# A two-layer decoder kernel on one core: order of the last block of the first experts, masks of the second self-attention, and the sum of four tables at the end

**Profile.** How to read it: one execution, slowest core, us unless ns; L and a number is a source line. 1 busy time by engine, 2 the same in 40 slices (tenths; PEclk the granted TensorE clock), 3 DMA queues, 4 the chain that set the end, 5 groups by cost and what they waited for, 6 DMA issues and landing times.

```text
span 1361.3 us, 22946 instructions
## 1 busy us (share of the span) xinstructions
PE 1196.1 (88%) x7487; PEld 760.2 (56%) x7487; DVE 868.7 (64%) x2150; ACT 609.6 (45%) x1522; POOL 425.9 (31%) x569
## 2 busy tenths in 40 slices
PE   7687999899976968979999999999979991899995
PEld 3454665566853427646668436665336661555554
DVE  1587887755279896566663887756876644355552
ACT  1246777688182110246730016750237732566650
POOL 2162774554100001335540004440064424122232
PEclk9899999999978988989997999999989995899998
DMA  8064998000011000210012000000061035232215
GB/s 306 8 208 138 324 324 263 17 1 1 1 32 46 1 0 1 78 63 1 2 42 91 1 0 1 1 1 1 0 236 46 1 129 218 78 88 84 82 51 163
DMA packets 61171, 106.51 MB, mean 78 GB/s; under 512 B 5312, under 2 KB 49856, under 8 KB 57792
## 3 DMA queue, kind: packets, MB, share of 16 engines
q1 hardware_dynamic: 57216, 94.29, 20.7%
q0 software_dynamic: 3840, 10.75, 2.2%
HBM read 57.44 MB, written 47.59 MB: 77 GB/s over the span
## 4 chain that ended last, share of the span: by engine, by line
PE 69%; DVE 18%; issue 4%; POOL 4%; ACT 1%; DMA 1%; SPq 0%; POOLq 0%; DVEq 0%; ACTq 0%
PE ps L739 8%; PE ps L728 7%; PE ps L1019 5%; PE ps L720 4%; PE ps L748 4%; PE ps L721 4%; PE ps L1076 3%; PE ps L1071 3%; PE ps L850 2%; PE ps L688 2%; POOL mem L1959 2%; PE ps L1094 2%; PE ps L998 2%; PE ps L922 2%; PE ps L902 1%
## 5 line engine op out<-in xcount | busy, mean ns | idle before, releaser
L1959 POOL TENSOR_SCALAR mem<-mem 128x512 f32<-128x512 f32 x256 | 178.0, 700 | 312.9 <-DVE mem L1246 309.5
L1241 DVE TENSOR_REDUCE mem<-ps 128x1 f32<-128x512 f32 x256 | 175.5, 687 | 112.1 <-PE ps L721 103.5
L1759 ACT ACTIVATE mem<-ps,mem 128x512 f32<-128x512 f32 x256 | 177.3, 696 | 16.1 <-DVE mem L1241 12.1
L728 PE MATMUL ps<-mem 128*128 128x128 f32 x1024 | 160.5, 280 | 15.7 <-POOL mem L1959 15.1
L728 PEld LDWEIGHTS ps<-mem 128*128 128x128 f32 x1024 | 119.7, 142 | 70.8 <-POOL mem L1959 51.8
L1752 ACT ACTIVATE mem<-ps 128x512 f32<-128x512 f32 x192 | 116.0, 606 | 92.6 <-PE ps L728 92.4
L720 PE MATMUL ps<-rounded_at 128*128 128x512 f32 x256 | 125.9, 492 | 11.6 <-DVE rounded_at L1230 7.7
L739 PE MATMUL ps<-mem 128*64 128x256 f32 x1024 | 124.9, 386 | 2.4 <-ACT mem L1752 2.4
L1727 ACT ACTIVATE rounded_at<-ps 64x512 fp32r<-64x512 f32 x64 | 37.9, 592 | 178.8 <-PE ps L1000 160.8
L721 PE MATMUL ps<-rounded_at 128*128 128x512 f32 x256 | 103.9, 406 | 0.0
L1934 POOL TENSOR_SCALAR mem<-mem 128x1 f32<-128x1 f32 x48 | 9.2, 192 | 275.1 <-DVE mem L1181 256.0
(11 more groups left out here) (275 smaller groups left out, 2672.9 us busy)
## 6 DMA issues: line engine op xcount, KB each, us to landing
slots<-mem SPq DMA_DIRECT2D x15, 2312.0 KB, 10.1
mem<-in_f_w_dram SPq DMA_DIRECT2D x16, 1024.0 KB, 9.4
mem<-slots SPq DMA_DIRECT2D x96, 68.0 KB
mem<-in_f_w_dram SPq DMA_DIRECT2D x24, 256.0 KB, 3.2
mem<-in_x_wq_dram SPq DMA_DIRECT2D x2, 2048.0 KB, 13.3
mem<-in_x_wo_dram SPq DMA_DIRECT2D x2, 2048.0 KB, 8.5
mem<-parts SPq DMA_DIRECT2D x16, 256.0 KB, 6.0
mem<-in_x_wqr_dram SPq DMA_DIRECT2D x1, 1536.0 KB, 6.8
```

What stands on the lines that cost most here:

```text
L728: mm = pe.transpose(ps[3 + j % 2][:, k * P:(k + 1) * P], PR[j % 6][:, k * P:(k + 1) * P], ident)
L1241: dve.tensor_reduce(nmax[:, i % 8:i % 8 + 1], ps[SB[lay][i % len(SB[lay])]][:, :], AX.X, ALU.max, negate=True)\
L1759: act.activation(PR[i % 6], ps[SB[lay][i % len(SB[lay])]][:, :], ACT.Exp, bias=nmax[:, i % 8:i % 8 + 1], accum_out=esum[:, i % 8:i % 8 + 1 ...
L1959: pool.tensor_scalar(PR[i % 6], PR[i % 6], rinv[:, i % 8:i % 8 + 1], 1.0, ALU.mult, ALU.mult)\
```

**Old kernel.**

- three runs: 1354.77, 1355.98, 1362.33 us; median 1355.98
- the profiled execution: 1363.55 us; its span is 1361.3 us, 2.25 us lie around it
- busy: PE 1196.1 us (88%), DVE 868.7 (64%), ACT 609.6 (45%), POOL 425.9 (31%)
- mean granted clock of TensorE: 0.939 of full

**Reference program.**

```
x = layernorm(x + self_attention_0(x))         # over channels
x = layernorm(x + cross_attention_0(x, ctx))
x = layernorm(x + experts_0(x))                # 8 experts, top 2, values rounded to MXFP8, plus a shared one
x = layernorm(x + self_attention_1(x))         # 16 heads, window of 128 keys
x = layernorm(x + cross_attention_1(x, ctx))
x = layernorm(x + experts_1(x))                # 32 experts + 16 chunks, top 4
```

**Change tried.** Three parts. **Experts 0.** DVE does activations 12 to 15 in a row, then `hidden_masked(1)`, then roundings 6 and 7, then `hidden_masked(2)` and `(3)`. PE leaves `hidden_transposes(2)` and `(3)` out of the hidden part; it makes them ahead of output products 1 and 3. The output products of this sublayer use four banks, `ps[0]` to `ps[3]`: product t < 4 waits until DVE has read hidden product 12 + t from the bank, product t >= 4 until DVE has added product t - 4; the transposes of the normalised tiles come four tiles behind. **Self-attention 1.** KEEP goes from 1 to 0: from pair 3 on two mask products in place of three. **Tail.** SP issues the transfers of R[0] and R[1], ACT those of R[2] and R[3]. DVE adds R[3] to R[2] in SBUF, two tiles at a time, and PE adds three tables per tile.

```diff
-        KEEP_FIRST, KEEP = 6, 1
+        KEEP_FIRST, KEEP = 6, 0
...
+        def output_bank(n, t):
+            return ps[t % 4 if n == 2 else 2 + t % 2]
+
+        def parts_loaded(eng, choices):
+            v = parts.rearrange("(t p) d -> p t d", p=P)
+            for i in range(8):
+                eng.wait_ge(s_put[i], 16 * STEPS // 8)
+            for q in range(NT // 2):
+                for j in choices:
+                    eng.dma_start(R[j][:, 2 * q:2 * q + 2, :], v[...]).then_inc(s_back[q], 16)
...
-            for i in range(8):
-                sp.wait_ge(s_put[i], 16 * STEPS // 8)
-            for q in range(NT // 2):
-                for j in range(K1):
-                    sp.dma_start(R[j][:, 2 * q:2 * q + 2, :], ...).then_inc(s_back[q], 16)
+            parts_loaded(sp, (0, 1))
...
+                behind = 4 if n == 2 else 2
                 for t in range(NT):
                     g = NT * n + t
-                    if g >= 2:
+                    if n == 2 and t in (1, 3):
+                        hidden_transposes(t // 2 + 2)
+                    if n == 2 and t >= 4:
+                        pe.wait_ge(y_added, g - 3)
+                    elif n != 2 and g >= 2:
                         pe.wait_ge(y_added, g - 1)
-                    product(t, ps[2 + t % 2][:, 0:D]).then_inc(o_ready, 1)
-                    if t >= 2 and not last:
-                        normed_turned(n, t - 2)
+                    product(t, output_bank(n, t)[:, 0:D]).then_inc(o_ready, 1)
+                    if t >= behind and not last:
+                        normed_turned(n, t - behind)
...
-                    for t in range(NT - 2, NT + 1):
+                    for t in range(NT - behind, NT + 1):
...
-                    if s >= 1:
+                    if s in (1, 2):
                         hidden_transposes(s - 1)
-                hidden_transposes(3)
...
             def experts_layer0_out(t, bank):
+                if t < 4:
+                    pe.wait_ge(f_hh, 13 + t)
...
-                    for j in range(K1):
-                        mm = pe.matmul(ps[t][:, 0:D], ident, R[j][:, t, :], start=False, stop=j == K1 - 1)
-                    mm.then_inc(y_added, 1)
+                    pe.matmul(ps[t][:, 0:D], ident, R[0][:, t, :], start=False, stop=False)
+                    pe.matmul(ps[t][:, 0:D], ident, R[1][:, t, :], start=False, stop=False)
+                    pe.wait_ge(s_back[t // 2], 16 * K1 + 1)
+                    pe.matmul(ps[t][:, 0:D], ident, R[2][:, t, :], start=False, stop=True).then_inc(y_added, 1)
...
-                    if w % 2 == 1:
-                        dve.wait_ge(f_hh, w + 1)
-                        quantised(k, rawa[k % 2], piece(w // 2))
-                    if w in (4, 8):
-                        masked(w // 4 + 1)
-                    if w == 10:
-                        hidden_masked(0)
-                    if w == 14:
-                        hidden_masked(1)
+                for n in range(8):
+                    if n < 7:
+                        activated(2 * n)
+                        if n in (2, 4):
+                            masked(n // 2 + 1)
+                        if n == 5:
+                            hidden_masked(0)
+                        activated(2 * n + 1)
+                    if n == 6:
+                        activated(14)
+                        activated(15)
+                        hidden_masked(1)
+                    dve.wait_ge(f_hh, 2 * n + 2)
+                    quantised(NW8 + 8 + n, rawa[n % 2], piece(n))
...
+                def parts_added(q):
+                    dve.wait_ge(s_back[q], 16 * K1)
+                    two = slice(2 * q, 2 * q + 2)
+                    dve.tensor_tensor(R[2][:, two, :], R[2][:, two, :], R[3][:, two, :], ALU.add).then_inc(s_back[q], 1)
+
+                parts_added(0)
                 for t in range(NT):
...
+                    if t % 2 == 0 and t + 2 < NT:
+                        parts_added(t // 2 + 1)
...
+                parts_loaded(act, (2, 3))
```

More of the change, by code:

```diff
@@ L179, in program @@
         s_put = [sem(f"rows_out{i}") for i in range(8)]
-        s_back = [sem(f"parts_loaded{i}") for i in range(4)]
+        s_back = [sem(f"parts_loaded_and_added{i}") for i in range(4)]
         row_ld = [sem(f"rows_loaded{i}") for i in range(4)]
@@ L343, in turned_bank @@
             return ps[3 + 3 * (t % 2)] if n == 4 and t < 4 else ps[4 + t % 2]
+        def output_bank(n, t):
[6 more added lines that the diff above has]
+                for j in choices:
+                    eng.dma_start(R[j][:, 2 * q:2 * q + 2, :], v[:, NT * (j + 1) + 2 * q:NT * (j + 1) + 2 * q + 2, :]).then_inc(s_back[q], 16)
         block = ctx.enter_context(nc.Block())
@@ L453, in _ @@
                     sp.dma_start(rows1[HALF * h:HALF * h + HALF, i % 8, :], slots[bass.ds(row, HALF), :]).then_inc(row_ld[i % 4], 16)
-            for i in range(8):
-                sp.wait_ge(s_put[i], 16 * STEPS // 8)
-            for q in range(NT // 2):
-                for j in range(K1):
-                    sp.dma_start(R[j][:, 2 * q:2 * q + 2, :], blocks_of(parts)[:, NT * (j + 1) + 2 * q:NT * (j + 1) + 2 * q + 2, :]).then_inc(s_back[q], 16)
+            parts_loaded(sp, (0, 1))
             for t in range(NT):
@@ L807, in experts_layer0 @@
                     mm.then_inc(f_up, 1)
[L808 to L818, removed]
                 for s in range(4):
@@ L836, in experts_layer0, with hidden_transposes @@
                         mm.then_inc(f_h, 1)
-                    if s >= 1:
+                    if s in (1, 2):
                         hidden_transposes(s - 1)
-                hidden_transposes(3)
+            def hidden_transposes(s):
+                pe.wait_ge(q_d, NW8 + 8 + 2 * s + 2)
+                if s == 0:
+                    pe.wait_ge(f_qt_ev, 4)
+                if s >= 2:
+                    pe.wait_ge(f_ht_ev, s - 1)
+                dst = ps[6 + s % 2][:, :].bitcast(BF16).rearrange("p (c t) -> p c t", c=DC)
+                for t in range(4):
+                    for c in range(2):
+                        mm = pe.transpose(dst[:, c, t * P:(t + 1) * P], q8[:, s, t, c * P:(c + 1) * P], identb)
+                mm.then_inc(f_ht, 1)
             def experts_layer0_out(t, bank):
+                if t < 4:
+                    pe.wait_ge(f_hh, 13 + t)
                 pe.wait_ge(f_hm, 2 * (t // 4) + 2)
@@ L1177, in output_and_layernorm @@
                     dve.wait_ge(o_ready, g + 1)
-                    dve.tensor_tensor(X[:, t, :], ps[2 + t % 2][:, 0:D], X[:, t, :], ALU.add).then_inc(y_added, 1)
+                    dve.tensor_tensor(X[:, t, :], output_bank(n, t)[:, 0:D], X[:, t, :], ALU.add).then_inc(y_added, 1)
                     dve.wait_ge(y_added, g + 1)
@@ L1390, in experts_layer0, with activated @@
                 dve.wait_ge(f_qt, 4)
-                for w in range(16):
-                    k = NW8 + 8 + w // 2
+                def activated(w):
                     dve.wait_ge(f_hs, w + 1)
-                    dve.tensor_tensor(rawa[k % 2][:, (w % 2) * D:(w % 2 + 1) * D], ps[w % 4][:, D:2 * D], sh0[w % 4],
+                    dve.tensor_tensor(rawa[w // 2 % 2][:, (w % 2) * D:(w % 2 + 1) * D], ps[w % 4][:, D:2 * D], sh0[w % 4],
                                       ALU.mult).then_inc(f_hh, 1)
-                    if w % 2 == 1:
-                        dve.wait_ge(f_hh, w + 1)
-                        quantised(k, rawa[k % 2], piece(w // 2))
-                    if w in (4, 8):
-                        masked(w // 4 + 1)
-                    if w == 10:
-                        hidden_masked(0)
-                    if w == 14:
+                for n in range(8):
[9 more added lines that the diff above has]
+                        activated(15)
                         hidden_masked(1)
+                    dve.wait_ge(f_hh, 2 * n + 2)
+                    quantised(NW8 + 8 + n, rawa[n % 2], piece(n))
                 for s in range(2, 4):
```

**After the run.** The kernel now needs 1.1% less time.

The changed kernel takes **1339.59 us** (median of 4 runs, 1337.85 to 1345.16), the kernel before, in runs taken beside them, 1355.38 (1354.49 to 1362.33): a ratio of 0.9892 with a 95% interval of 0.987 to 0.9913, 14.6 us less. The forecast was 1342.4, in a range from 1335 to 1351. The profiled execution took 1339.69 (span 1337.4); the one of before took 1363.55, so the two profiles stand 23.9 us apart, 9.3 more than the kernels do. Where those 9.3 lie has to be settled before a stage is compared with a stage.

The account below looks back on a forecast made before the run. Each place has its own limit: DVE then TensorE in experts 0, TensorE in self-attention 1, transfers, TensorE and DVE in the tail. Gains 6.8 + 4.4 + 2.4 = 13.6 us off the median 1355.98 give 1342.4, range 1335 to 1351.

Parts of the forecast that it names:

- 7.6 less 0.8: End of experts 0: overlapping DVE's and TensorE's stages gains 7.6 us, less 0.8 for a clock fall; net 6.8.
- The new hole: Experts 0, before output product 4: TensorE waits 2.5 us for DVE, from 527.4 to 529.95.
- The middle that was taken for the clock's fall: Experts 0, behind the 2.5 us of rest: half clock costs between 0 and 1.65 us, taken as 0.8.
- 4.4: Self-attention 1: 20 mask products of 0.22 us count, 4.4 us gained, ends 0 and 5.0, if POOL keeps up.
- 2.4: Tail: three tables on TensorE and DVE setting the pace gain 2.4 us, ends 0.9 and 4.9.
- taken as 0: Tail, ACT issuing half the transfers: 0 us gained, ends 0 and 0.9, as 3.9 of 4.37 us are bytes.
- statistics 0.69 and normalising 0.54 are 1.23 a tile: Tail, after tile 1: DVE sets the pace at 1.23 us a tile, plus 0.72 per addition after tiles 2 and 4.
- DVE without idle time between tiles: Tail, a sign that would show the forecast: DVE runs from tile to tile without idle time.
- the ends of 0.9 and 4.9: Tail's gain: 0.9 us if the last groups land late, 4.9 if DVE's work costs nothing and issues save 0.9.
- its candidate: Stretch 723.4 to 740.1 at half clock, worth up to 8.3 us, perhaps why the profiled execution stood 7.6 above the median.
- That of the clock: Rival, after 548: a half-clock stretch like that at 723.4 in the median execution costs about 7 us, 1349.4; chance 0.15.
- The slower one: Rival, self-attention 1: clock falls, each half-clock iteration costs 3.2 us; with ten, 1374; chance 0.07.

Follow-up runs that it names:

- one step further: Changed kernel with the transposes of stage 3 ahead of output product 2 in place of 3: 1334.89 us, ratio 0.985 [0.9812, 0.9888].

**Why the prediction was right, and where its sizes were off.**

- **Experts 0: right, 7.6 less 0.8.** Every time of the working came within 0.3 us (activation 12 lay 0.37 earlier, so the part as a whole is 0.5 longer than worked out): product 0 from 506.07 to 513.19 (506.3 to 513.3), product 4 at 529.79 (529.95), end 548.16 (548.0). The new hole is 2.52 us, as forecast. The middle that was taken for the clock's fall stands for something with two values: behind the hole the product takes 3.49 us in three of five profiles and 5.16 in two, 1.67 more, which was the upper end. The mean over five is 0.7, close to the 0.8 by luck of the mix, and as a price of the hole it was wrong: the two that pay it save 0.8 us in product 0 and some 1.7 behind the layernorm. Up to the first mask of self-attention 1 the five take 90.1 to 90.9 us, and the kernels with the old order 97.3 to 98.1. Measured 6.6 by the runs against a net of 6.8.
- **Self-attention 1: right, 4.4.** The loop gave 4.3, an iteration 0.20. POOL kept up. Waits of the changed kernel from 590 to 665 (us in total, times, longest):

```profile
PEld ps L935 <- POOL mem L2023: 3.0, 8, 0.6
...
PE ps L935 <- POOL mem L2023: 0.3, 1, 0.3
```

  The weight loads of the transposes waited at times, the matmuls once, for 0.3, and TensorE was busy 67.50 of 67.50 us from pair 4 on.
- **The tail: right in its mechanism, 2.4 was too small.** Between the two profiles the tail gave 4.35: the first group landed 0.86 earlier behind the last scatter (taken as 0, with 0.9 as the end), the first tile came 2.55 us behind it instead of 3.82, 1.27 less (0.95 was taken), and from there to the last normalised tile 12.3 instead of 14.5, 2.2 less (1.45 was taken). The last step failed at "statistics 0.69 and normalising 0.54 are 1.23 a tile" and at an addition of 0.72: in a row without waits DVE's instructions overlap, a tile takes 1.13, and an addition lengthens it by 0.45. "DVE without idle time between tiles" was wrong by 0.6 us here (0.49 and 0.15) and by 1.95 in the changed kernel's other profile (1.32 and 0.63), and still the sum was too small. By the means of the table 4.6, inside the ends of 0.9 and 4.9.
- **The queues: taken as 0, and on the whole nothing that can be measured.** With two queues the first group landed 5.1 to 5.3 us behind the last scatter in every profile, with one 6.0 to 7.2: the 0.9 us of saved issue time are there, at times more. The argument that nearly all of the first group's time is bytes, and that two queues bring nothing, failed for the landing. The whole kernel with the queues alone stays at 1.0001 [0.9979, 1.0022], which holds a gain of 0.9 as well as none. The Trainium skill's rule that only sequencer time is saved (DMA: Bandwidth & Descriptors, Issuing engines are not separate DMA queues) agrees with most of these landings.
- **The level: wrong in its candidate.** The stretch at half clock from 723.4 to 740.1 was named as what made the profile of before 7.6 us slower than its median, "which other executions may not have". All have it. The changed kernel's:

```profile
712.00:729.00 17.00, 17.00 (x85) 14.88 (x86) 3.90 (x7) 0.00 (x0) 0.00 (x0) 0.50 0.00 0
```

  The excess lay in experts 1 (4.8 us, above), some 0.6 in product 0, and about 3 us between 754 and the start of experts 1; in return its first pairs of self-attention 1, at 16.2 us, were 1.7 quicker than in the five other profiles with its order of experts 0. Taking the gain off the median, not off the profile, kept the forecast right in spite of it.
- **The sum.** 6.8 + 4.4 + 2.4 = 13.6 against 14.6; the first two at their size, the tail about 2 more; the three runs of one edit alone give 16.2. All these lie within what the runs resolve. None of the rivals came true. That of the clock had its condition met, since every execution has the stretch, but the kernel before has it too, and it costs no difference. The slower one, a clock that falls inside self-attention 1, found no stretch under 1.00 in the loop of any profile.

**What to carry to other kernels.**

- Where two stages with different limits run one behind the other in a queue, ask which of the first stage's late products the second really needs, then write out each engine's order against times; look at the place where the next wait will arise, since here the same method, one step further, gave 2.8 us more.
- Before a profile's excess over the median is put down to something odd in it, compare the untouched stages of several executions: an odd stretch that is in all of them explains nothing.
- Filler products that hold up the clock must be weighed against their own time, by taking them out and comparing the stretch in several executions.
- A clock fall behind a new hole is not an added cost by itself: compare up to the next point that all versions share, since another fall may be missing there.

**What was not expected of the hardware.**

- A rest of TensorE of 2.5 us sometimes lowers the clock behind it and sometimes does not, in the same kernel and at the same place: 5.16 us for a product in two of five profiles, 3.49 in three. Where it did, the slow products 20 us later, behind the layernorm, were missing.
- Without any rest TensorE ran 17 to 20.5 us at a clock of 0.50 in every profile. In the changed kernel's stretch from 712 to 729 these were f32 products of 64 columns with weights of 64x128 and 64x64, and then, for the last 4 us, of 192 columns with weights of 128x128. The loop of self-attention 1, as busy, ran 67 us at 1.00.
- The same stage of 1281 matmuls took 154.5 us of busy time in one execution and 150.5 in another, and 2.8 of the 4.8 us by which the whole stage differed arose at a clock of 1.00 in both: an execution's stage can be off by 3% (159.8 against 155.0 us), while four medians of the kernel before lay within 0.1% (1355.38 to 1356.55).
